# Channel sums of 7 jobs as four column groups, scaled as 128x288 and spread by DMA, in a two-layer normalised product kernel

### What does this kernel compute?

```python
def _gn(v, G=32, eps=1e-5):
    B_, H_, W_, C_ = v.shape
    g = v.reshape(B_, H_, W_, G, C_ // G)
    m = jnp.mean(g, axis=(1, 2, 4), keepdims=True)
    s = jnp.var(g, axis=(1, 2, 4), keepdims=True)
    return ((g - m) / jnp.sqrt(s + eps)).reshape(v.shape)

def conv(x, kernel_w, kernel_b):          # both layers, K = 7, O = C = 128
    kern = jnp.einsum('bchw,fc->bfhw', x, kernel_w) + kernel_b[None, :, None, None]
    kern = kern.reshape(B, O, K, H, W)
    return jnp.einsum('bchw,bokhw->bohw', x, kern)

x = x + conv(_gn(x), w0, b0)
x = x + conv(_gn(x), w1, b1)
```

### What was edited?

For 7 jobs (13, 16, 18, 21, 24, 26, 28) the channel sum is taken from x in float32 with 32 columns of ones, once for each quarter of 288 positions, each into its own 32 partitions of one PSUM bank. ScalarE scales the 128x288 tile; four DMAs write one row of each quadrant to memory, and one DMA reads the 1152 values back into all 128 partitions. Job (1, 4) becomes NATIVE. Two more layer-1 hi parts are on ScalarE (HI1_ON_ACT; the GpSimd ones fall from 8 to 5), one more scaling of s is on VectorE, and the hand-set places, the chain batches and the order of jobs are set anew.

```diff
-ORDER = "00001011000101011010010010111111"
+ORDER = "00001011000011010110010010111111"
...
-NATIVE = ((0, 0), (0, 1), (0, 2))
-ADD_BY_DMA = (0, 1, 2, 3, 4, 5, 7, 8, 9, 10, 11)
-HI1_ON_ACT = (5, 7, 8, 9, 10, 11, 12, 13)
-SUM1_FROM_HI = (8, 9, 10, 11)
-S_ON_DVE = (2, 3, 6, 8, 12, 13)
+NATIVE = ((0, 0), (0, 1), (0, 2), (1, 4))
+ADD_BY_DMA = (0, 1, 2, 3, 4, 5, 6, 7, 8, 9, 11)
+HI1_ON_ACT = (3, 5, 6, 7, 8, 9, 10, 11, 12, 14)
+SUM1_FROM_HI = (8, 9, 10, 11, 12)
+S_ON_DVE = (2, 3, 5, 10, 12, 14, 23)
+SPREAD_BY_DMA = (13, 16, 18, 21, 24, 26, 28)
...
-S_PLACES = (-0.9, 1.15, 3.05, 5.05, 7.05, 8.05, 10.05, 12.1, 14.05, 16.05, 18.05, 20.05, 22.05, 24.05, 25.1, 28.05,
-    30.05, 32.05, 34.05, 36.05, 38.05, 40.05, 42.05, 44.05, 46.05, 48.05, 50.05, 52.05, 54.1, 56.05, 58.05, 60.05)
+S_PLACES = (-0.9, 1.15, 3.05, 5.05, 7.05, 8.05, 10.05, 12.05, 14.05, 16.05, 18.1, 20.05, 21.05, 23.05, 23.15,
+    25.05, 27.05, 29.05, 32.05, 33.05, 35.05, 37.05, 40.05, 42.05, 44.05, 45.05, 47.05, 49.05, 51.05, 56.05, 58.05,
+    60.05)
...
-STORE_ORDER = (0, 1, 2, 3, 4, 6, 5, 7, 8, 9, 10, 12, 11, 13, 14)
+SP_ORDER = (("store", 0), ("store", 1), ("store", 2), ("rows", 13), ("spread", 13), ("rows", 16), ("spread", 16),
+    ("store", 3), ("store", 4), ("rows", 18), ("spread", 18), ("rows", 21), ("store", 5), ("spread", 21), ("store",
+    6), ("store", 7), ("rows", 24), ("spread", 24), ("rows", 26), ("spread", 26), ("store", 8), ("rows", 28),
+    ("spread", 28), ("store", 9), ("store", 10), ("store", 12), ("store", 11), ("store", 13), ("store", 14))
...
+SPREAD_RING = 3
+ROW_RING = 2
+ROWS = 4
...
+        def s_of(p):
+            if p in SPREAD_BY_DMA:
+                return s_wide[:, SPREAD_BY_DMA.index(p) % SPREAD_RING]
+            return s_sb[:, plan.scaled.index(p) % S_RING]
+
+        def wait_s_free(e, p):
+
+            i = plan.scaled.index(p) - S_RING
+            if i >= 0:
+                e.wait_ge(y_ready, UNITS * (plan.scaled[i] + 1))
+
...
-            last = GROUPS - 1
-            for g in STORE_ORDER:
+            def write_rows(p):
+                i = SPREAD_BY_DMA.index(p)
+                wait_s(sp, p)
+                for j in range(ROWS):
+                    sp.dma_start(s_rows[i, j:j + 1], s_row[QUADRANT * j:QUADRANT * j + 1, i % ROW_RING]).then_inc(s_written[p], 16)
+
+            def spread(p):
+                i = SPREAD_BY_DMA.index(p)
+                sp.wait_ge(s_written[p], 16 * ROWS)
+                if i >= SPREAD_RING:
+                    sp.wait_ge(y_ready, UNITS * (SPREAD_BY_DMA[i - SPREAD_RING] + 1))
+                sp.dma_start(s_of(p), s_rows[i].rearrange("j n -> (j n)").partition_broadcast(C)).then_inc(s_spread[p], 16)
+
+            def store(g):
                 if g in ADD_BY_DMA:
                     sp.wait_ge(y_added[g], 16)
                 else:
                     sp.wait_ge(added, added_count(slot[1, g], UNITS - 1))
                 sp.dma_start(out[g], x_sb[:, g]).then_inc(stored, 16)
+
+            last = GROUPS - 1
+            for kind, which in SP_ORDER:
+                if kind == "rows":
+                    write_rows(which)
+                elif kind == "spread":
+                    spread(which)
+                else:
+                    store(which)
             for a in range(UNITS):
                 part = slice(UNIT * a, UNIT * (a + 1))
                 sp.wait_ge(added, added_count(slot[1, last], a))
...
-                wait(act, y_ready, UNITS * (p + 1 - S_RING))
-                nc.scalar.activation(thirds(s_sb[:, p % S_RING]), s_ps[:, :, 0:S_COLS], ACT.Identity,
+                if p in SPREAD_BY_DMA:
+                    i = SPREAD_BY_DMA.index(p)
+                    if i >= ROW_RING:
+                        act.wait_ge(s_written[SPREAD_BY_DMA[i - ROW_RING]], 16 * ROWS)
+                    nc.scalar.activation(s_row[:, i % ROW_RING], s_ps[:, 0, 0:ROW], ACT.Identity,
+                                         scale=inv_var[:, column:column + 1],
+                                         bias=s_bias[:, column:column + 1]).then_inc(s_ready, 1)
+                    return
+                wait_s_free(act, p)
+                nc.scalar.activation(thirds(s_of(p)), s_ps[:, :, 0:S_COLS], ACT.Identity,
                                      scale=inv_var[:, column:column + 1],
                                      bias=s_bias[:, column:column + 1]).then_inc(s_ready, 1)
...
-                if (layer, g) in NATIVE:
+                if (layer, g) in NATIVE or p in SPREAD_BY_DMA:
                     if layer == 0:
                         pe.wait_ge(x_loaded[g], 16)
                     else:
                         wait_x1(pe, g)
+                if p in SPREAD_BY_DMA:
+                    for j in range(ROWS):
+                        at = slice(QUADRANT * j, QUADRANT * (j + 1))
+                        mm = nc.tensor.matmul(s_ps[at, 0, 0:ROW], ones[:, 0:QUADRANT].bitcast(F32),
+                                              x_sb[:, g, ROW * j:ROW * (j + 1)], start=True, stop=True)
+                    mm.then_inc(sums_ready, 1)
+                    return
+                if (layer, g) in NATIVE:
...
+                    if p in SPREAD_BY_DMA:
+                        wait_hi(pe, layer, g)
+                        wait_lo(pe, p)
...
+                    if p in SPREAD_BY_DMA:
+                        dve.wait_ge(s_spread[p], 16)
+                    else:
+                        wait_s(dve, p)
```

More of the change, by code:

```diff
@@ L29 @@
 LAYERS = 2
-ORDER = "00001011000101011010010010111111"
-CHAIN_SIZES = (1, 2, 3, 3, 2, 4, 5, 1, 2, 3, 2, 4)
-NATIVE = ((0, 0), (0, 1), (0, 2))
-ADD_BY_DMA = (0, 1, 2, 3, 4, 5, 7, 8, 9, 10, 11)
-HI1_ON_ACT = (5, 7, 8, 9, 10, 11, 12, 13)
-SUM1_FROM_HI = (8, 9, 10, 11)
-S_ON_DVE = (2, 3, 6, 8, 12, 13)
+ORDER = "00001011000011010110010010111111"
+CHAIN_SIZES = (1, 2, 3, 3, 2, 4, 4, 2, 3, 3, 2, 3)
+NATIVE = ((0, 0), (0, 1), (0, 2), (1, 4))
+ADD_BY_DMA = (0, 1, 2, 3, 4, 5, 6, 7, 8, 9, 11)
+HI1_ON_ACT = (3, 5, 6, 7, 8, 9, 10, 11, 12, 14)
@@ L51 @@
-MEAN_SQUARE_PLACES = (-0.9, 0.35, 1.3, 4.05, 5.2, 9.1, 11.35, 16.05, 18.05, 21.05, 23.15, 27.05)
-ROOT_PLACES = (-0.85, 0.45, 1.5, 4.15, 7.1, 9.2, 15.05, 16.15, 19.05, 22.05, 24.1, 27.1)
-W_ACT_PLACES = {("weights", 0): 0.05, ("weights hi", 0): 0.25, ("weights", 1): 0.5, ("weights hi", 1): 1.55}
-S_PLACES = (-0.9, 1.15, 3.05, 5.05, 7.05, 8.05, 10.05, 12.1, 14.05, 16.05, 18.05, 20.05, 22.05, 24.05, 25.1, 28.05,
-    30.05, 32.05, 34.05, 36.05, 38.05, 40.05, 42.05, 44.05, 46.05, 48.05, 50.05, 52.05, 54.1, 56.05, 58.05, 60.05)
@@ L57 @@
-STAT_PLACES = (-0.85, 1.1, 4.05, 7.1, 12.05, 17.05, 25.05, 31.05, 35.05, 41.05, 46.1, 54.05)
+HI0_PLACES = (-0.95, 0.1, 0.15, 0.3, 1.2, 1.25, 4.1, 4.3, 4.15, 6.1, 9.05, 13.2, 15.05, 16.15, 17.1, 21.05)
+SQUARE0_PLACES = (None, None, 0.25, 1.15, 1.05, 1.4, 1.5, 1.6, 4.25, 7.1, 9.25, 13.05, 13.15, 18.1, 16.1, 19.1)
+HI1_PLACES = (3.05, 5.05, 6.05, 6.05, None, 9.3, 11.1, 11.2, 13.3, 18.05, 21.1, 21.2, 22.25, 28.1, 28.1, 30.05)
+SQUARE1_PLACES = (0.4, 1.3, 1.55, 8.1, 8.05, 9.15, 11.05, 11.15, 16.05, 21.15, 20.05, 22.1, 22.2, 25.05, 26.1,
+    28.05)
@@ new lines @@
+MEAN_SQUARE_PLACES = (-0.9, 0.35, 1.35, 4.05, 7.05, 9.1, 13.1, 17.05, 19.05, 22.05, 26.05, 28.15)
+ROOT_PLACES = (-0.85, 0.45, 1.45, 4.2, 7.15, 9.2, 13.25, 17.15, 19.15, 22.15, 26.15, 28.2)
+W_ACT_PLACES = {("weights", 0): 0.05, ("weights hi", 0): 0.2, ("weights", 1): 0.5, ("weights hi", 1): 1.1}
+S_PLACES = (-0.9, 1.15, 3.05, 5.05, 7.05, 8.05, 10.05, 12.05, 14.05, 16.05, 18.1, 20.05, 21.05, 23.05, 23.15,
+    25.05, 27.05, 29.05, 32.05, 33.05, 35.05, 37.05, 40.05, 42.05, 44.05, 45.05, 47.05, 49.05, 51.05, 56.05, 58.05,
+    60.05)
@@ L58 @@
+STAT_PLACES = (-0.85, 1.1, 4.05, 7.1, 12.1, 18.05, 23.1, 30.05, 34.05, 41.05, 47.1, 54.05)
 W_PE_PLACES = {("warm up", 0): -0.95, ("turn", 0): -0.8, ("rows", 0): -0.75, ("turn", 1): 1.05}
@@ L61 @@
                (3.05, 3.1, 3.15, 3.2, 3.25, 3.3, 3.35, 3.4, 3.45),
[10 rows of a table removed]
-OTHER_DVE_PLACES = {("square", 0): -0.95, ("biases", 0): -0.8, ("square", 1): -0.65, ("biases", 1): -0.6, ("rows",
[L73 to L78, removed]
-STORE_ORDER = (0, 1, 2, 3, 4, 6, 5, 7, 8, 9, 10, 12, 11, 13, 14)
[10 rows of a table added]
+OTHER_DVE_PLACES = {("square", 0): -0.95, ("biases", 0): -0.8, ("square", 1): -0.65, ("biases", 1): -0.6, ("rows",
+    0): -0.55, ("scale sums", 2): 6.05, ("scale sums", 3): 11.1, ("scale sums", 5): 16.1, ("scale sums",
+    10): 37.15, ("scale sums", 12): 43.1, ("scale sums", 14): 47.1, ("scale sums", 23): 84.1}
+ADD_PLACES = {0: 8.05, 1: 10.05, 2: 10.1, 3: 17.05, 4: 17.1, 5: 20.05, 6: 21.05, 7: 22.05, 8: 26.05, 9: 28.05,
+    11: 30.1}
+W_LO_PLACES = {0: -0.95, 1: 4.05}
+SP_ORDER = (("store", 0), ("store", 1), ("store", 2), ("rows", 13), ("spread", 13), ("rows", 16), ("spread", 16),
+    ("store", 3), ("store", 4), ("rows", 18), ("spread", 18), ("rows", 21), ("store", 5), ("spread", 21), ("store",
```

(21 more changed lines are left out.)

### What does the profiler show before the change?

One profiled execution on the slowest core, in us unless ns is written; L12 is line 12 of the kernel. 1 busy time (PEld: TensorE's weight loads), 2 busy tenths in 40 slices (PEclk: granted clock), 3 DMA queues, 4 the chain that ended last, 5 costly groups with the idle time before them and its releaser, 6 DMA issues.

```text
span 128.0 us, 2213 instructions; the slowest of 8 cores (124.7 to 128.0 us)
## 1 busy us (share of the span) xinstructions
PE 114.3 (89%) x676; PEld 102.1 (80%) x676; DVE 108.1 (84%) x267; ACT 102.1 (80%) x171; POOL 98.5 (77%) x58
## 2 busy tenths in 40 slices
PE   4997998997899899989999999999998999998930
PEld 4775674786899799879898989998997979997720
DVE  1225965999969999999999999999999988889990
ACT  4219879999859999999999989999899999644400
POOL 5000079999749999999999998999999899996000
PEclk9999999999679999999999999999999999999995
DMA  3989999999810946991085564388919409599996
GB/s 89 232 261 308 337 326 341 301 364 332 313 46 0 183 186 119 207 343 73 0 161 205 109 147 189 122 161 167 344 73 177 192 0 187 113 284 251 354 409 254
DMA packets 6699, 26.42 MB, mean 206 GB/s; under 512 B 800, under 2 KB 800, under 8 KB 6688
## 3 DMA queue, kind: packets, MB, share of 16 engines
q1 hardware_dynamic: 5040, 19.79, 43.6%
q0 software_dynamic: 1648, 6.50, 26.6%
HBM read 10.36 MB, written 9.44 MB: 155 GB/s over the span
## 4 chain that ended last, share of the span: by engine, by line
DVE 43%; PE 21%; issue 12%; DMA 10%; ACT 8%; SPq 2%; DVEq 0%; ACTq 0%
DVE z_ps L717 16%; DVE x_sb L725 11%; PE z_ps L588 10%; DMA x_sb<-x 10%; PE s_ps L567 9%; DVE s_sb L647 6%; DVE y_sb L717 4%; ACT act_junk L405 3%; ACT x_hi L389 3%; ACT s_sb L427 2%; PE s_ps L558 2%; SPq L349 1%; DVE beta L697 1%; DVE mean_w L679 1%; DVE stat_ps L689 1%
## 5 line engine op out<-in xcount | busy, mean ns | idle before, releaser
L468 POOL TENSOR_TENSOR x_lo<-x_sb,x_hi 128x1152 fp32r<-128x1152 f32 x29 | 79.8, 2833 | 3.0 <-PE z_ps L588 2.5
L427 ACT ACTIVATE s_sb<-s_ps,s_bias,inv_var 128x1152 f32<-128x1152 f32 x26 | 34.1, 1310 | 8.2 <-PE s_ps L567 3.4
L717 DVE SCALAR_TENSOR_TENSOR z_ps<-z_ps,beta,s_sb 128x576 f32<-128x576 f32 x42 | 34.4, 819 | 2.1 <-PE z_ps L588 1.0
L405 ACT ACTIVATE act_junk<-x_sb 128x1152 bf16<-128x1152 f32 x30 | 34.6, 1155 | 0.7 <-DMA x_sb<-x 0.7
L725 DVE TENSOR_TENSOR x_sb<-z_ps,x_sb 128x576 f32<-128x576 f32 x42 | 31.8, 756 | 0.8
L588 PE MATMUL z_ps<-x_hi,wt_hi 128*128 128x288 f32 x116 | 27.6, 320 | 3.9 <-DVE x_sb L725 3.0
L588 PEld LDWEIGHTS z_ps<-x_hi,wt_hi 128*128 128x128 f32 x116 | 19.2, 190 | 8.0 <-DVE x_sb L725 6.6
L588 PE MATMUL z_ps<-x_lo,wt_hi 128*128 128x288 f32 x116 | 25.1, 298 | 0.0
L588 PE MATMUL z_ps<-x_hi,wt_lo 128*128 128x288 f32 x116 | 25.0, 297 | 0.0
L567 PE MATMUL s_ps<-x_hi,ones 128*128 128x384 f32 x87 | 22.0, 362 | 1.4 <-DVE s_sb L647 0.9
L567 PE MATMUL s_ps<-x_lo,ones 128*128 128x384 f32 x87 | 20.2, 340 | 0.0
(11 more groups left out here) (61 smaller groups left out, 111.5 us busy)
## 6 DMA issues: line engine op xcount, KB each, us to landing
x_sb<-x SPq DMA_DIRECT2D x16, 576.0 KB, 17.0
out<-x_sb SPq DMA_DIRECT2D x15, 576.0 KB, 3.2
x_sb<-y_sb POOLq DMA_DIRECT2D x11, 576.0 KB, 5.2
w_in<-w SPq DMA_DIRECT2D x2, 448.0 KB, 9.1
out<-x_sb SPq DMA_DIRECT2D x2, 288.0 KB, 3.0
b_in<-b POOLq DMA_DIRECT2D x2, 3.5 KB, 8.0
```

What stands on the lines that cost most here:

```text
L405: nc.scalar.activation(act_junk[:, n % 2], x_sb[:, g], ACT.Square, accum_out=to).then_inc(squared, 1)
L427: nc.scalar.activation(thirds(s_sb[:, p % S_RING]), s_ps[:, :, 0:S_COLS], ACT.Identity, scale=inv_var[:, column:column + 1], bias=s_bias[: ...
L468: nc.gpsimd.tensor_tensor(lo_of(p), x_sb[:, g], hi_of(layer, g).bitcast(F32), ALU.subtract).then_inc(lo_ready, 1)
L717: nc.vector.scalar_tensor_tensor(out=to, in0=z, scalar=beta[:, column:column + 1], in1=unit_of(s_sb[:, p % S_RING], a), op0=ALU.add, op1=A ...
```

### How fast was the old version?

| | |
|---|---|
| median of 3 runs | 130.16 us (129.91 to 131.04) |
| the profiled execution: time | 129.75 us |
| the profiled execution: span, slowest core (all cores) | 128.0 us (124.7 to 128.0) |
| ScalarE busy, 40 to 100 us | 58.3 of 60 us |
| GpSimd busy, 40 to 100 us | 59.1 of 60 us |
| VectorE busy, by stage: 0-20, 20-40, 40-60, 60-80, 80-100, 100-128 us | 9.4, 17.7, 19.8, 19.1, 19.5, 22.6 us |
| TensorE busy, by the same stages | 17.2, 18.0, 18.8, 19.3, 19.3, 21.6 us |
| DMA engines' mean busy share, by the same stages | 0.87, 0.76, 0.69, 0.48, 0.66, 0.76 |
| VectorE on the chain that ended last | 43% |

### What was expected?

Four engines nearly full, VectorE leading the chain except some 15 us of TensorE from 98 us; gains of 1.9 and 2 us less 1.5 us scaling and 0.5 us stall gave 1.9 us less, 128.3 us, range 125.0 to 132.5.

### Faster or slower?

Slower: a run takes 15.2% more time than it did.

The change made the kernel slower: 151.12 us (median of 4 runs, 149.49 to 152.94) against 130.03 us before, a ratio of 1.152 (95% interval 1.139 to 1.165). The profiled execution took 152.94 us with a span of 151.2 us on its slowest core (143.7 to 151.2 us over the cores).

The account below looks back on a forecast made before the run.

Parts of the forecast that it names:

- the latency term: Between a sum and its multiplication: scaling, small write and 576 KB spread take 5 to 7 us; job 13 may stall 0.5 us.
- the sum: Kernel total: gains of 1.9 and perhaps 2 us, costs of 1.5 us VectorE scaling and 0.5 us stall; 1.9 us less.
- The strongest way to the other side: Spreads queue behind adds and stores, land in 8 us or more; VectorE stalls 1 us at five jobs: 133.3 us; slower 0.28.
- The column groups: TensorE's seven sums: four matmuls side by side take 0.42 us, not 1.04, saving 4.3 us; one after another, losing 4.3.
- The charge for a NATIVE sum: On TensorE, an estimated 0.6 us given back from the column groups' 4.3 us saving.
- The busy times: Engine work over the kernel: ScalarE about 5 us less, GpSimd 6.7 us less, VectorE 1.5 us more.
- The 3.9 us: On the path: 1.9 us from jobs 24, 26, 28 where TensorE leads, perhaps 2 us from shorter VectorE waits elsewhere.

### Why was the prediction wrong?

**Main cause.** The values of s that go through memory come too late: VectorE waits for them, and then TensorE for VectorE. The kernel took 1.152 times the time of the one before, 19.8 us more. With the seven multiplications reading a fixed tile and all transfers still made, it took 136.7 us, 1.048 times the time before: the waits are 13.6 of the 19.8 us. Another 4.8 us are the transfers themselves, which push the last stores out: without them it took 131.9 us. The last 1.4 us are the rest of the change, the new order and places with what they save and cost.

**The step that failed was the latency term.** The prediction estimated 5 to 7 us for scaling, small write and spread, and a stall of about 0.5 us at job 13. Job 13 did not wait for its spread. For the jobs 16, 21 and 28 the way from the scaled tile to the multiplication took 11.2 to 11.4 us, the scaling not counted, against the 5 units of about 1.6 us, some 8 us, that the hand-set places leave between a sum and its multiplication. VectorE stood still for 4.8, 4.4 and 3.6 us. Where the sum had 0.5 us for stalls, taking the waits away gave back 13.6 us. The estimate took the 3.2 us in which a store landed before as the nearest price of a spread. Measured, the spreads landed in 3.5 to 8.1 us (median 4.6). Issue and writing of the four rows took 2.4 us while the DMA engines were 0.01 busy, but 6.4 us while they were 0.92 busy with two adds of 576 KB. The page of the kernel before had this in its row of the DMA engines' busy share, one digit for 3.2 us, which goes from 9 to 0 and back:

```profile
DMA  3989999999810946991085564388919409599996
```

The mean share by stage, 0.48 to 0.76 from 20 us on, hid it.

**The strongest way to the other side was named, and undersized.** The prediction said that spreads of 8 us or more, behind adds and stores, would stall VectorE by 1 us at each of five jobs, 5 us in all. Late values behind adds and stores were the right mechanism. But only one spread took 8 us; for the other two long waits the row writes were as long as the spread or longer (6.4 us and then 4.8 us; 5.6 us and then 5.5 us), a part that the prediction called small. The stalls were few and most of 4 to 5 us. A stall also costs more than its wait: on core 0 VectorE's direct waits for the spread values came to 14.7 us, but from its first to its last job it took 128.0 us, against 107.9 us with the waits taken away. On the slowest core TensorE, stopped for 4.5 us, came back at a granted clock of 0.66 between 85 and 95 us, and after a later stall at 0.50 between 107 and 112 us. VectorE's waits for products were 7.8 us, against 3.1 us with the waits for spreads taken away. Both the chance of slower (0.28) and the range were too small for a term that no row had priced.

**The bandwidth was left out.** The prediction priced the spreads as latency alone. They are 4.1 MB beside 26.4 MB, issued ahead of stores on one queue. With no engine waiting for them, stores landed in 7.8 us instead of 3.2, and SyncE waited 6.9 us for the last ones, against 2.2 us before. Part of this may be order and not bandwidth: SyncE issued no store from 111 to 119 us, while it wrote and spread the last of the seven, and then six in 7.6 us, with the DMA engines full from 120 to 135 us. No run moved the stores ahead of the spread, so how the 4.8 us divide is open. In the changed kernel itself the stalls hide this.

**The column groups run side by side, as forecast, but save less than half of what was forecast.** The four float32 matmuls of 32 columns of ones and 288 positions took 0.62 us at full clock. Four float32 matmuls over as many positions, one after another, took 1.94 us as the product of a NATIVE job. The prediction had 0.42 and 1.66 us: it took the 415 ns of one record of the profile for a matmul, but a float32 matmul has two records there, and 1.94 us for four is 0.49 us for one. The Trainium skill, TensorEngine Tiling (Array Packing), Key Properties, says that tiles work in parallel. This trace agrees, with 0.62 us against 1.94 us. Against the six matmuls (1.06 us) the sum itself is 0.44 us shorter. But the six matmuls of the product right behind it took 1.01 us, and 0.82 us behind the old form of sum. The pair is 1.63 us against 1.88 us, so that a sum saves about 0.25 us and not 0.62, and seven of them less than 2 us and not 4.3. The charge for a NATIVE sum was a slip: the new NATIVE job (1, 4) is job 13, itself one of the seven; only its products cost more (1.94 us against 1.60 us).

**The busy times came nearly as forecast, and bought nothing.** GpSimd fell by 6.3 us (6.7 forecast), ScalarE by 3.4 (5; a quarter-wide scaling took 0.59 us and not 0.45), VectorE rose by 1.4 (1.5). The 3.9 us that the prediction took from the shorter sums and from shorter waits of VectorE did not appear: with s free of charge and no transfers the kernel still took 1.4 us more than before (ratio 1.011, 1.006 to 1.016). VectorE, which led the chain, has more to do and does not wait less. In that run, on core 0, it was busy for 100.6 us from its first to its last job against 99.8 us before, and idle for 7.2 us against 6.0 us. Its waits for products there were 3.1 us against 1.5 us. From job 9 to job 13 alone it fell 3.0 us back (17.6 against 14.6 us), but it was busy for 17.1 of these 17.6 us: a third scaling of s of 1.5 us stands there, where the kernel before had two, and more steps of the statistics, and about 0.5 us each came back ahead of this stretch and behind it. Which of the new places costs the added waits was not tried. Nor was the share of the new order itself: with the sums as before in the new places the kernel took 137.4 us, which charges the places with longer sums than they were made for.

### What carries over to other kernels?

A value that goes from an engine through memory to all partitions needs the latency of two dependent DMAs, and of their issue, on DMA engines as busy as they will be then, not on idle ones: here 11 us where 5 to 7 were reckoned. Look at the DMA share just around the place of use, and at which transfers are issued right ahead of it, not at the stage's mean. And before work is taken off three engines, see whether the fourth, which the others feed in a fixed order with two buffers, gains by it: here VectorE led the chain and got more work, and a stall there cost its length and then the slower refill.

### What did the runs show of the hardware?

- The DMA queue that issues a small write did not change how long the write takes on busy DMA engines. From the last of four issues until job 16's rows were done it took 3.6 us on SyncE's queue (DMA share 0.92) and 3.5 us on ScalarE's (0.89), against 0.9 us for job 13's on idle engines (0.01). What the queue changed is the issue: four of them took SyncE 1.4 us for job 13 and 2.7 to 3.8 us for jobs 16 and 18, and ScalarE 1.4 us for each of these.
- Four column groups of float32 matmuls in one PSUM bank ran largely side by side: 0.62 us for four of 288 positions, where four of that length one after another took 1.94 us. The six product matmuls right behind them took 0.2 us longer than behind a sum of the old form (1.01 against 0.82 us).
- 4.1 MB of extra transfers did not lengthen the work of any compute engine. On core 0, from job 0 to job 31, VectorE took 107.9 us with them and 107.8 us without, and each engine's busy time was the same to 0.1 us. They only moved the end of the stores, by 4.8 us of the kernel's time.
